# The embed from eight chunks of 32 channels, and the inner layer of the bias table by TensorE

### What does this kernel compute?

```
z    = einsum('bchpwq,ocpq->bohw', gn(x), w_embed) + b_embed       # patches of 4 x 4, 32 x 32 tokens
bias = table[idx],  table = relu(rel @ cpb_w1.T + cpb_b1) @ cpb_w2.T   # 63 x 63 offsets, 512 hidden, 8 heads
q, k, v = split(z_tokens @ w_qkv.T + b_qkv)
o    = softmax(q * scale @ k.T + bias) @ v
z2   = o @ w_proj.T + b_proj
x1   = x + einsum('bchw,copq->bohpwq', z2, w_unembed) + b_unembed
g    = gn(x1)
out  = x1 + g * sigmoid(mean(mlp(dct_sums(g))))
# gn: 32 groups of 8 channels; a mean and a variance for each group over the whole image
```

### Which lines change?

The image is kept in another order in SBUF: partition 32p + c of chunk j holds the rows of phase p of channel 32j + c. A unit's product contracts 32 channels and the 4 row phases at once, and chunk j feeds units 4j to 4j + 3. Each chunk has its own mean, variance and scaling; the small steps for them stand in the units of CHAIN_AT. A chunk is loaded by four DMAs, one for each p, each reading every fourth row (the first chunk in two pieces), and the weights in the matching order. In the table, the sum of the row and column term comes from a product of 8 rows (weights and positions, each in a high and a low part) into PSUM; ScalarE and VectorE rectify from there. The heads' product stands in four column groups of TensorE. The 8 dummy products ahead of the first unit are gone. GpSimd reads all rows for its cosine sums from memory, in parts between the weights. The diff, cut to its core:

```diff
+KT_IN = 3 + 8
...
-HID_ON_VECTOR = 6
-IN_PARTS = (0, 1, 2, 6, 7)
+GRID = TAB_ROWS * REL
+TAB_GROUPS = 2
+TAB_PAIRS = 2 * TAB_GROUPS * KT
+RELU_ON_VECTOR = (1, 4, 7, 10, 13)
+CHUNKS = 8
...
+STATS_AHEAD = 4
+STATS_AFTER = [4, 2, 2, 2, 2, 3, 3, 2] + [2] * 16
+CHAIN_AT = {1: 1, 5: 2, 8: 3, 12: 4, 16: 5, 20: 6, 24: 7}
...
-FILL = 8
+FILL = 0
...
+        chunks = image[:, :, :].rearrange("k o (j n) -> k (o j) n", j=4)
+        chunk_planes = chunks.rearrange("k j (h w q) -> k j q h w", w=WP_, q=PT)
...
-            k, qp = divmod(e, 2)
-            i, nh = divmod(k, 2)
-            return i // 4, i % 4, 2 * qp, nh
+            return e // 4, 2 * (e % 2), e // 2 % 2
...
+        def relu_operands(n):
+            step, half = divmod(n, 2)
+            return (hid[step % 3][:, 2 * half:2 * half + 2, :],
+                    PS[n % 3][:, :].rearrange("p (b n) -> p b n", b=2)[:, :, 0:GRID])
+
+        def grid_operands(cb):
+            shape = [8, TAB_ROWS, REL]
+            return (rel_grid[:, cb, :].rearrange("k (r c) -> k r c", c=REL),
+                    at_row[:, TAB_ROWS * cb:TAB_ROWS * cb + TAB_ROWS].unsqueeze(2).broadcast_to(shape),
+                    at_col[:, :].unsqueeze(1).broadcast_to(shape))
...
-            def load_x(k, pieces=1):
-                ch, part = divmod(k, 8)
-                rows = 16 // pieces
-                for first in range(16 * part, 16 * part + 16, rows):
-                    name = f"x_in{k}" if pieces == 1 else f"x_piece{(first - 16 * part) // rows}"
-                    sp.dma_start(image[:, ch, W * first:W * (first + rows)].rearrange("c (h w) -> c h w", w=W),
-                                 x[128 * ch:128 * ch + 128, first:first + rows, :]).then_inc(s[name], 16)
+            def load_chunk(j, pieces=1):
+                rows = HP // pieces
+                for i in range(pieces):
+                    name = f"x_in{j}" if pieces == 1 else f"x_piece{i}"
+                    for p in range(PT):
+                        sp.dma_start(chunks[32 * p:32 * p + 32, j, W * rows * i:W * rows * (i + 1)].rearrange("c (h w) -> c h w", w=W),
+                                     x[32 * j:32 * j + 32, PT * rows * i + p:PT * rows * (i + 1) - PT + p + 1:PT, :]).then_inc(s[name], 16)
...
-            for k in range(8):
-                load_x(k, 4 if k == 7 else 1)
-                if k == 7:
-                    sp.dma_start(consts[:, :], a["consts"]).then_inc(s["const_in"], 16)
-            for w in range(W_SLOTS):
-                load_embed_w(w)
-            for k in range(8, 16):
-                if k == 16 - late:
-                    sp.wait_ge(s["tab_mm"], TAB_STEPS)
-                if k >= 14:
-                    load_embed_w(W_SLOTS + k - 14)
-                load_x(k)
...
+            sp.dma_start(consts[:, 0:256], a["consts"][:, 0:256]).then_inc(s["const_in"], 16)
+            load_chunk(0, 2)
+            load_embed_w(0)
+            load_embed_w(1)
+            sp.dma_start(vec[:, 0:12], a["columns"]).then_inc(s["columns_in"], 16)
+            load_chunk(1)
+            load_embed_w(2)
+            load_embed_w(3)
+            sp.dma_start(consts[:, 256:], a["consts"][:, 256:]).then_inc(s["rest_in"], 16)
+            load_chunk(2)
+            load_chunk(3)
...
+            windows_after = {1: (0,), 2: (1,), 3: (2,), 4: (3, 4), 5: (5, 6)}
+            for i in range(6):
+                load_embed_w(W_SLOTS + 2 * i)
+                load_embed_w(W_SLOTS + 2 * i + 1)
+                if i == 0:
+                    sp.wait_ge(s["tab_out"], 16 * TAB_GROUPS)
+                if i == 2:
+
+                    sp.wait_ge(s["tab_mm"], TAB_GROUPS * KT)
+                    sp.dma_start(w_qkv[:, :, :], a["w_qkvt"].rearrange("(k p) o -> p k o", p=128)).then_inc(s["wqkv_in"], 16)
+                    sp.dma_start(w_proj[:, :, :], a["w_projt"].rearrange("(k p) o -> p k o", p=128)).then_inc(s["wproj_in"], 16)
+                if i < 4:
+                    load_chunk(4 + i)
+                for h in windows_after.get(i, ()):
                     load_window(h)
...
-            sp.wait_ge(s["xl_done"], plane_parts(SUBS - 1))
+
+            sp.wait_ge(s["c_done"], 20)
             load_bias(sp, 0)
+            load_bias(sp, 1)
+            load_window(7)
...
-            for cb in range(TAB_STEPS):
-                if cb >= len(hid):
-                    pool.wait_ge(s["tab_mm"], cb - len(hid) + 1)
-                for kt in range(KT - 1 if cb < HID_ON_VECTOR else KT):
-                    nc.gpsimd.tensor_tensor(*hidden_units(cb, kt), ALU.add).then_inc(s["hid_pool"], 1)
+            nc.gpsimd.memset(at_row[:, REL:REL + 1], 0.0).then_inc(s["zeros_done"], 1)
+
+            pool.wait_ge(s["zeros_done"], 2)
+            pool.wait_ge(s["prep_done"], 8)
+            for cb in range(2, TAB_STEPS):
+                nc.gpsimd.tensor_tensor(*grid_operands(cb), ALU.add).then_inc(s["grid_pool"], 1)
+            for n in range(ROW_SLOTS):
+                load_rows(pool, n)
...
+            for j in range(7):
+
+                if j:
+                    rstd_x(j + 1)
+                for i in range(3):
+                    take_rows(*divmod(taken, 4))
+                    taken += 1
+                    if i == 0 and j == 0:
+                        rstd_x(1)
+                    if i:
+                        weight_low(2 * j + i + 1, 2 * j + i + 2)
+            while taken < 4 * LOADS:
+                take_rows(*divmod(taken, 4))
+                taken += 1
...
+            def relu(n):
+                act.wait_ge(s["pre_mm"], n + 1)
+                if n >= 6:
+                    act.wait_ge(s["tab_mm"], n // 2 - 2)
+                to, src = relu_operands(n)
+                nc.scalar.activation(to, src, ACT.Relu).then_inc(s["relu_act"], 1)
...
+            relu(1)
+            relu(4)
+            x_stats(0)
+            x_stats(1)
+            for i, n in enumerate(RELU_ON_VECTOR[2:]):
+                relu(n)
+                x_stats(2 * i + 2)
+                x_stats(2 * i + 3)
             x_dev(0)
             x_veps(0)
+            for n in range(8, 8 + STATS_AHEAD // 2):
+                x_stats(n)
             x_negm(0)
-
-
-            done = 0
+            for n in range(8 + STATS_AHEAD // 2, 8 + STATS_AHEAD):
+                x_stats(n)
+
+
+            done = 8 + STATS_AHEAD
...
+                more = range(done, done + STATS_AFTER[e]) if e < len(STATS_AFTER) else ()
+                done += len(more)
+                for i, n in enumerate(more):
+                    x_stats(n)
+                    if i == 0 and e in CHAIN_AT:
+                        x_dev(CHAIN_AT[e])
+                if e in CHAIN_AT:
+                    if not more:
+                        x_dev(CHAIN_AT[e])
+                    x_veps(CHAIN_AT[e])
+                if e - 1 in CHAIN_AT:
+                    x_negm(CHAIN_AT[e - 1])
...
+            for kt in range(KT):
+                ins = nc.tensor.transpose(PB[0][0:8, 128 * kt:128 * kt + 128], w1_parts[:, kt, :].bitcast(f32), ident)
+            ins.then_inc(s["turned_mm"], 1)
+
+            def table_hidden(n):
+                step, half = divmod(n, 2)
+                g, kt = divmod(step, KT)
+                if n >= 3:
+                    pe.wait_ge(*relu_done(n - 3))
+                for b in range(2):
+                    cb = 4 * g + 2 * half + b
+                    if kt == 0:
+                        pe.wait_ge(*grid_ready(cb))
+                    ins = nc.tensor.matmul(PS[n % 3][:, 512 * b:512 * b + GRID], w1_turned[:, 128 * kt:128 * kt + 128], rel_grid[:, cb, :],
+                                           start=True, stop=True)
+                ins.then_inc(s["pre_mm"], 1)
+
+            def table_heads(step):
+                g, kt = divmod(step, KT)
+                pe.wait_ge(*relu_done(2 * step))
+                pe.wait_ge(*relu_done(2 * step + 1))
+
+                heads = table_in[:, KT_IN * kt + 3:KT_IN * kt + 3 + 32]
+                for i in range(4):
+                    ins = nc.tensor.matmul(PB[g][32 * i:32 * i + 32, 0:GRID], heads, hid[step % 3][:, i, :],
                                            start=kt == 0, stop=kt == KT - 1)
                 ins.then_inc(s["tab_mm"], 1)
+
+            pe.wait_ge(s["turned_done"], 1)
+            for n in range(TAB_PAIRS):
+                table_hidden(n)
+                if n >= 3 and n % 2:
+                    table_heads((n - 3) // 2)
...
+            x_group_var(0)
...
+                if e in CHAIN_AT:
+                    x_group_mean(CHAIN_AT[e])
...
+                    if q and e in CHAIN_AT:
+                        x_group_var(CHAIN_AT[e])
```

More of the change, by code:

```diff
@@ L177, in build @@
         rstd1 = vec[:, 56:58]
+        mvx = vec_x[:, 0:2 * CHUNKS].rearrange("p (j t) -> p j t", t=2)
+        devx, varx, vepsx, rstdx, negmx, meanx = (vec_x[:, (2 + i) * CHUNKS:(3 + i) * CHUNKS] for i in range(6))
         mean, gneg, centre = vec[:, 60:62], vec[:, 62:64], vec[:, 64:66]
@@ L318, in load_embed_w @@
```

(107 more changed lines are left out.)

324 lines of the change are left out of this document (117 added, 207 removed).

### What did one profiled run look like?

One profiled execution on the slowest core, in us unless ns is written; L12 is line 12 of the kernel. 1 busy time (PEld: TensorE's weight loads), 2 busy tenths in 40 slices (PEclk: granted clock), 3 DMA queues, 4 the chain that ended last, 5 costly groups with the idle time before them and its releaser, 6 DMA issues.

```text
span 510.2 us, 6320 instructions; the slowest of 8 cores (499.9 to 510.2 us)
## 1 busy us (share of the span) xinstructions
PE 429.4 (84%) x2316; PEld 293.9 (58%) x2316; DVE 329.2 (65%) x452; ACT 260.3 (51%) x336; POOL 346.1 (68%) x215
## 2 busy tenths in 40 slices
PE   7899999999989999976999999879999999950000
PEld 4127888788857656543555556528887888840000
DVE  4978993433212667754887787956599999868000
ACT  4669887888412767764876888551010000008300
POOL 5974554999999999999999999999995000000000
PEclk8999888888888888995999999998999999975555
DMA  7999854445338979999767555369721111007998
GB/s 208 328 327 334 292 144 82 83 82 102 84 77 181 235 197 258 225 227 264 232 177 190 128 162 165 125 190 337 279 62 42 41 46 38 1 0 270 355 353 339
DMA packets 39486, 92.59 MB, mean 181 GB/s; under 512 B 19928, under 2 KB 20248, under 8 KB 34456
## 3 DMA queue, kind: packets, MB, share of 16 engines
q1 hardware_dynamic: 35824, 78.95, 53.5%
q0 software_dynamic: 3632, 13.24, 9.6%
HBM read 70.02 MB, written 21.07 MB: 179 GB/s over the span
## 4 chain that ended last, share of the span: by engine, by line
POOL 58%; issue 15%; PE 10%; ACT 5%; DVE 3%; DMA 1%; ACTq 0%; SPq 0%; POOLq 0%; DVEq 0%
POOL dct_sums L527 14%; POOL dct_sums L508 14%; POOL x_rows L510 11%; POOL x_rows L504 11%; PE wide L1068 6%; POOL x_rows L291 3%; PE banks L1051 3%; ACT image L740 3%; POOL w_low L462 2%; POOL dct_sums L519 2%; DMA image<-in_x 1%; DVE bn L765 1%; POOL dct_sums L557 1%; DVE x_split L817 1%; ACT x_split L629 1%
## 5 line engine op out<-in xcount | busy, mean ns | idle before, releaser
L895 DVE CUSTOM_DVE_ANT_0 logit<-wide,bias 128x1024 f32<-128x1024 f32 x64 | 78.2, 1222 | 50.2 <-PE wide L1131 42.1
L684 ACT ACTIVATE prob<-logit,neg_max 128x1024 f32<-128x1024 f32 x64 | 73.6, 1150 | 46.1 <-DVE neg_max L895 46.0
L1068 PE MATMUL wide<-x_split,w_high 128*128 128x512 f32 x256 | 89.2, 434 | 1.5 <-POOL w_low L462 0.9
L1245 PE MATMUL wide<-z,w_high 128*128 128x512 f32 x256 | 80.8, 397 | 0.1
L1143 PEld LDWEIGHTS wide<-consts,prob 128*128 128x128 f32 x512 | 58.6, 146 | 33.1 <-ACT prob L684 26.6
L1143 PE MATMUL wide<-consts,prob 128*128 128x128 f32 x512 | 73.7, 290 | 2.7 <-ACT prob L684 2.0
L527 POOL TENSOR_TENSOR dct_sums<-dct_sums,x_rows 128x1024 f32<-128x1024 f32 x30 | 72.3, 2409 | 0.2
L508 POOL TENSOR_TENSOR dct_sums<-dct_sums,x_rows 128x1024 f32<-128x1024 f32 x30 | 71.7, 2390 | 0.7
L1068 PEld LDWEIGHTS wide<-x_split,w_high 128*128 128x128 f32 x256 | 55.1, 217 | 13.1 <-DVE x_split L817 2.4
L510 POOL TENSOR_TENSOR x_rows<-x_rows,consts 128x1024 f32<-128x1024 f32 x30 | 57.6, 1920 | 2.4
L1131 PE MATMUL wide<-k_stack,q_stack 96*128 96x512 f32 x128 | 48.9, 465 | 7.7 <-DVE neg_max L895 7.7
(11 more groups left out here) (164 smaller groups left out, 651.4 us busy)
## 6 DMA issues: line engine op xcount, KB each, us to landing
image<-in_x SPq DMA_DIRECT2D x23, 1024.0 KB, 17.7
x_out<-image SPq DMA_DIRECT2D x16, 1024.0 KB, 18.2
x_rows<-in_x POOLq DMA_DIRECT2D x25, 512.0 KB, 6.9
image<-in_x SPq DMA_DIRECT2D x16, 512.0 KB, 8.5
bias<-bias_windows SPq DMA_DIRECT2D x32, 240.0 KB, 6.2
w_raw<-in_w_embed SPq DMA_DIRECT2D x16, 256.0 KB, 2.9
w_raw<-in_w_unembed SPq DMA_DIRECT2D x16, 256.0 KB, 2.6
late_parts<-late SPq DMA_DIRECT2D x4, 512.0 KB, 6.6
```

What stands on the lines that cost most here:

```text
L684: nc.scalar.activation(prob[:, t % 2, :], logit[:, t % 2, :], ACT.Exp, bias=mn[:, t:t + 1], scale=-1.0, accum_out=total[:, t:t + 1]).then_ ...
L895: nc.vector.tensor_tensor_reduce(out=logit[:, t % 2, :], in0=score_ps[:, :], in1=bias[:, h % 2, off:off + N], scale=1.0, scalar=3.0e38, op ...
L1068: ins = nc.tensor.matmul(PS[oh][:, 512 * nh:512 * nh + 512], parts[wt][:, q, 128 * oh:128 * oh + 128], x_split(e)[:, xt, q, :], start=e in ...
L1245: ins = nc.tensor.matmul(un_ps[g % 2][:, 512 * q:512 * q + 512], parts[wt][:, ch, q, :], z2[:, zt, ch, 512 * nh:512 * nh + 512], start=ch ...
```

### How fast was the old version?

| what | us |
|---|---|
| time, median of 3 runs (510.56 to 513.15) | 512.46 |
| the profiled execution's own time | 511.99 |
| its span, core 5, the slowest | 510.2 |
| spans of the 8 cores | 499.9 to 510.2 |
| TensorE busy | 429.4 (84%) |
| GpSimd busy | 346.1 (68%) |
| VectorE busy | 329.2 (65%) |
| ScalarE busy | 260.3 (51%) |

### Faster or slower?

Change in run time: +9.0%.

The changed kernel takes 557.3 us (median of 4 runs, 555.5 to 560.85), the kernel before on the same chip 512.16 us: a ratio of 1.0904, with a 95% interval from 1.0806 to 1.1001. The forecast was 502.5 us. It is 45 us slower, and the time comes in before the attention. The table gives, for all 8 cores, when the first product of the embed starts and when its last group does.

A forecast was written before the change was run, and what follows sets the result against it. TensorE was taken to bound the kernel where the change acts, with the gain in the embed's start: 512.5 - 11.5 for the earlier start + 2 given back, about 503. Predicted 502.5 us, 496 to 510 us 8 times in 10.

The forecast's parts named there:

- The strongest way to slower: Image loads: at half of 287 GB/s a chunk takes 14.6 us, stalling the embed, about 517 us; slower by over 0.5%: 0.12.
- The first unit was to need one chunk of 2 MB: Start of the embed: its first unit waits for only one 2 MB chunk, some 7 us at 287 GB/s.
- The table was to be a pipeline whose slowest engine is ScalarE: Table before the embed: ScalarE needs about 13.5 us, begun near 8.5 us, so the last product is near 24 us.
- the 29 or 30 forecast: Start of the embed: first product at 29 or 30 us, 11 to 12 us earlier.
- The 5.5 us from the end of the table to the first product: Between table and embed: the same 5.5 us from group mean to first product as before.
- Four statistics and the chain cost me 2 us: Embed: four statistics between the first two units and the VectorE-TensorE chain in seven units give back 2 us.
- the dummy products were to lie on no path: Ahead of the first unit: dropping the dummy products was to affect no path.
- All that follows should shift with it: After the embed's start: everything later moves by as much as the start does.
- GpSimd's row sums: GpSimd: its row sums start earlier and stay off the path.
- near 145: Embed of the kernel before: first product near 41 us, lasting about 101 us, ending near 145 us.

### Why was the prediction wrong?

**The main cause.** The forecast was 502.5 us, 10 below the kernel before. The changed kernel is 45 us above it because its loads are slow: from 8 to 40 us DMA moved 174 GB/s where the kernel before moved 325, VectorE waited 46.7 us for the image where it had waited 2.8, and the last product of the embed came at 196.6 us and not at 143.6. Two properties of the new loads make most of this, and both were overlooked.

One is a line of the diff that I took for bookkeeping: each load of embed weights now takes 32 rows out of each of four blocks. With whole blocks of weights alone the last product came at 161.8 us, 35 of the 53 us earlier, and the time was 1.052 of the kernel before instead of 1.090. Put into a kernel whose other loads were fast, the split alone moved the end of the embed from 140.8 to 160.2 us and the time from 1.016 (one execution) to 1.044 of the kernel before. The packets (192 fewer for 16 loads, 12 each) and the stretches at a share between 0.2 and 0.3 and 98 GB/s fit loads that run on 4 of the 16 DMA engines. On this reading all that was issued behind them on these four waits, and a chunk counts as loaded only when all engines are through.

The Trainium skill, "DMA: Bandwidth & Descriptors", section "Why a DMA increments its semaphore by 16 and not by 1", says that the number of engines is the largest up to 16 that divides the slowest dimension of both access patterns, and that of a DMA in a hardware queue, as SyncE's are, only the engines in use post to the semaphore when their data has landed. With an outermost count of 4 that is 4 engines; the packets and the shares here agree.

**The other property** is that each DMA of a chunk fills 32 partitions. In the kernel before, loads cut into DMAs of 32 partitions moved 224 GB/s in place of 325, with the engines' share at 1.02, and the last product came 25 us later. In the changed kernel, DMAs as many and as large that fill all 128 brought the last product to 167.4 us, 29 us earlier, and the time to 1.070 of the kernel before. The Trainium skill, "SBUF — State Buffer", section "Door 1: The DMA port swizzle", has partitions 0 to 31 reach 8 of 16 ports, with about 218 GB/s as the rate that large transfers approach; the 224 GB/s here are near that, 3% above it.

Which of the two weighs more stays open. Taken away alone, the split weights give back 35 us and the 32 partitions 29; put in alone, they cost 19 and 25 us (in two different kernels). The 35 and 29 us add up to more than the 53 us there are to lose: each cost hides behind the other, so either, taken away alone, looks like most of it.

**The strongest way to slower was: the chunks are read in runs of 512 bytes, and the image comes late.** The prediction named the effect (a late image, stalls of the embed, slower than before), and that was luck in part, as it blamed the wrong property. In the kernel before, 512-byte runs cut the rate from 325 to 234 GB/s, moved the last product 14.5 us back and cost 3.0% of the time; in the changed kernel, runs of 16 KB brought nothing back (175 GB/s, 567.5 us). The price was too small as well. At half the 287 GB/s a chunk was to take 14.6 us, 117 us for eight; the embed took 152, and 517 us was named, with a chance of 0.12 for slower.

**The first unit was to need one chunk of 2 MB, some 7 us at 287 GB/s.** This step failed. The rate of loads of 128 partitions in 8 KB runs was carried over to loads of 32 partitions in 512-byte runs, behind weights on four engines. The second chunk, whose first statistics stand ahead of the first unit, was there at 43.4 us on the slowest core.

**The table was to be a pipeline whose slowest engine is ScalarE, with its last product near 24 us.** This step failed too. TensorE was the slowest: it was busy for all 24 us from 12 to 36 us, at a granted clock of 0.50, and the table ended at 37.0 us; ScalarE was busy for 9.59 us. With the table's inner product on 128 rows in place of 8 the clock was 1.00 from 12 to 24 us and the 32 products took 9.7 us in place of 14.8. With the loads put right as well, the table ended at 26.1 us and the embed began at 31.8 us, near the 29 or 30 forecast, but even then TensorE was busy for all of 12 to 24 us and ScalarE for 8.44 us. The 5.5 us from the end of the table to the first product held. For the 45 us the low clock counts little while the image is late: 128 rows, put in beside runs of 16 KB, moved no time (571.0 us against 567.5). With faster loads it decides the start: with the image's loads on 128 partitions, or the weights whole, and the table on 8 rows, the first product still came at 43.3 us.

**"Four statistics and the chain cost me 2 us", and the dummy products were to lie on no path.** With loads and table put right, two cores at a clock near 1.00 needed 99.9 and 100.3 us for the embed, against 98.0 to 98.6 us in the kernel before at such a clock. So 2 us were given back there, as forecast in size, but not only by the steps named. The dropped dummy products had kept TensorE busy until the first unit. Without them its 12 products ran at 0.50 and took about 5 us, where they had taken about 3 at 1.00. No run puts them back. On the other six cores, with waits for the image of 8 to 14 us and a lower clock, the embed took 106.8 to 112.8 us. Even with all of it put right the kernel was not faster: 521.1 us against 511.3 to 518.8.

**"All that follows should shift with it"** held roughly: 53 us later at the end of the embed, 45 in the time. GpSimd's row sums stayed off the path: they ended at 456.5 us, and GpSimd then stood idle for 44.5 us. But the loads for them started earlier and took part of the slow stretch (with the bias table, 1.62 of 5.58 MB from 8 to 40 us); no run takes them away, and with the other loads put right they left 318 GB/s in all. A slip of 3 us in the sums changes nothing: 101 us from 41 us is 142, not "near 145"; the trace of the slowest core has 144.8.

### What carries over to other kernels?

Before a load's rate is carried over to a new access pattern, look at three things in the diff: how many partitions one DMA fills, how long its runs are, and the outermost count of both sides. The last is the easiest to miss. Here a narrow load in a shared queue held up the wide ones behind it, and the sign was a busy share of 0.2 to 0.3 at 98 GB/s. Costs in one queue overlap: take each away alone and also put each alone into the good kernel before saying which one matters. And when work is taken off one engine and given to another, work out the other's time as well: the table's products on TensorE had no term in the forecast.

### What did the runs show that I had not expected?

TensorE was busy without a break and still at the lower clock. With the table's inner product on 8 rows by 128 columns the granted clock was 0.50 (1.2 GHz) from 12 to 36 us; on 128 rows, of which 120 had weight 0, and the same columns it was 1.00 (2.4 GHz) from 12 to 24 us. The added rows also carried other values (1 in each), and no run tells rows from values. The kernel before, whose table products fill 128 rows by 8 columns, had 0.95 from 8 to 40 us.

A DMA share near 1 says nothing about the rate. It was 1.00 at 325 GB/s in the kernel before and 1.02 at 224 GB/s with DMAs of 32 partitions.
